# A selective-scan layer on eight cores: the scan over the state divided by delta, exponents formed by TensorE

## The edit

The kernel scans h/delta in place of h. With g = h/delta the recurrence is g_t = exp(A delta_t + ln delta_{t-1} - ln delta_t) g_{t-1} + B_t, so the second operand of a scan is B itself, and the sum over the states is multiplied by delta once per tile. A scan now covers 8 channels times 16 states in its 128 partitions, so one SBUF tile holds B for all scans of a chunk. The exponents are formed on TensorE from rows of delta and of its logarithm, each split into a high and a low bf16 part: these rows go through DRAM once per tile to be laid out anew (three writes and two reads of 0.5 MB or less in place of the loads of B), and two bf16 matmuls over 64 rows give the exponents of a pair in two PSUM banks. ScalarE then takes exp of 1024 columns at a time into SBUF. GpSimd multiplies by B as before and forms one difference per tile (the low parts). The sums use selection matrices in place of the identity. PSUM is now two banks of exponents, one of sums and five (was three) for the dense products. The order of the dense work and of ScalarE's work within a slot is new.

```diff
-        def times_b(g, p):                                       # VectorE
-                dve.tensor_tensor(out=s_bd[p % 2][:],
-                                  in0=p_dl[:].unsqueeze(1).to_broadcast([128, 2, TC]),
-                                  in1=s_B[p][:], op=OP.mult).then_inc(v_bd, 1)
         def scans(g, p, both=(0, 1)):
...
                 dve.tensor_tensor_scan(
-                    out=h_of(g, p)[:, j, :], data0=p_a[(g * N + n) % 3][:],
-                    data1=b_of(g, p, j), initial=s_state[:, i:i + 1],
+                    out=h_of(g, p)[:, j, :], data0=dec_of(P)[:, j, :],
+                    data1=s_brep[g // KE % 2][:],
+                    initial=s_state[:, i:i + 1],
                     op0=OP.mult, op1=OP.add).then_inc(v_scan, 1)
+        def times_delta(g):
+            w.wait_ge(pe_sum, (g + 1) * NP)
+            dve.scalar_tensor_tensor(out=p_Y[:], in0=s_f[:, g % 3], scalar=TINY, in1=p_Y[:],
+                                     op0=OP.add, op1=OP.mult).then_inc(v_dm, 1)
-        def times_b(g, p):                                       # GpSimd
-                pool.tensor_tensor(out=b[:],
-                                   in0=s_dl[g % 2][:].unsqueeze(1).to_broadcast([128, 2, TC]),
-                                   in1=s_B[p][:], op=OP.mult).then_inc(g_b, 1)
+        def split(g):
+            w.wait_ge(a_cast, g + 1)
...
+            pool.tensor_tensor(out=sp[:, 2:4, 1:TC + 1], in0=delta_log(g % 3),
+                               in1=sp[:, 0:2, 1:TC + 1], op=OP.subtract).then_inc(g_split, 1)
         def times_h(g, p):
...
-            pool.tensor_tensor(out=s_hb[q % 2][:], in0=h_of(g, p)[:], in1=s_B[p][:],
+            pool.tensor_tensor(out=s_hb[P % 3][:], in0=h_of(g, p)[:],
+                               in1=s_brep[g // KE % 2][:].unsqueeze(1).to_broadcast([128, 2, TC]),
                                op=OP.mult).then_inc(g_hb, 1)
+        def exponents(P):                                        # TensorE
+            g, p = P // NP, P % NP
...
+            for b in range(2):
+                rows = slice(64 * b, 64 * b + 64)
+                i = mm(p_e[:, b * TC:(b + 1) * TC], s_wx[g % 2][rows, p * 128:(p + 1) * 128],
+                       s_x[rows, g % 2, p, :], True, True)
+            i.then_inc(pe_e, 1)
         def state_sum(g, p):
...
-            mm(p_Y[:], s_identr[:], hb[:, 0, :], False, False)
-            mm(p_Y[:], s_identr[:], hb[:, 1, :], False, p == NP - 1).then_inc(pe_sum, 1)
+            mm(p_Y[:], pair_sel(g, p, 0), hb[:, 0, :], p == 0, False)
+            mm(p_Y[:], pair_sel(g, p, 1), hb[:, 1, :], False, p == NP - 1).then_inc(pe_sum, 1)
-        def decay(g, n):                                         # ScalarE
-            act.activation(p_a[(g * N + n) % 3][:], s_dl[g % 2][:], AF.Exp,
-                           scale=s_A[:, i:i + 1]).then_inc(a_exp, 1)
+        def decay(P):
+            w.wait_ge(pe_e, P + 1)
+            if P >= 3:
+                w.wait_ge(v_scan, 2 * P - 4)
...
+            act.activation(flat(dec_of(P)), p_e[:], AF.Exp).then_inc(a_exp, 1)
-        def delta_psum(g):
-            act.activation(p_dl[:], s_dl[g % 2][:], AF.Copy).then_inc(a_dlp, 1)
+        def delta_log_of(g):
+            act.activation(s_f[:, 3], s_f[:, g % 3], AF.Ln, bias=s_tiny[:]).then_inc(a_ldl, 1)
+        def delta_high(g):
+            act.activation(s_sp[g % 2][:, 0:2, 1:TC + 1], delta_log(g % 3), AF.Copy
+                           ).then_inc(a_cast, 1)
+        def rows_out(g):                                         # DMA queue
+            sync.dma_start(out=rows[:, 0:4], in_=sp[:, :, 1:TC + 1]).then_inc(d_rows, 16)
+            sync.dma_start(out=rows[:, 4:8:2], in_=sp[:, 0:4:2, 1:TC + 1]).then_inc(d_rows, 16)
+            sync.dma_start(out=rows[:, 5:8:2], in_=sp[:, 1:4:2, 0:TC]).then_inc(d_rows, 16)
+        def rows_in(g):
+            for b in range(2):
+                sync.dma_start(out=s_x[64 * b:64 * b + 64, g % 2], in_=rows_of(g)[:, 8 * b:8 * b + 8, :]
+                               ).then_inc(d_x, 16)
-ND = 3
+ND = 5
-    p_a = [psum(f"p_a{i}") for i in range(3)]
-    p_dl = psum("p_dl")
+    p_e = psum("p_e", 2)
```

More of the change, by code:

```diff
@@ L24 @@
 TILES = NCH * KE
-ND = 3
+ND = 5
+GROUPS = 2 * NP
+TINY = 2.0 ** -60
+PACE = 50
 LAST = NCH - 1
@@ L35, in live @@
     return 0 <= c < NCH
[L38 to L60, removed]
 def jobs_of(c, m):
     jobs = []
[L66 to L74, removed]
+    ahead = live(c + 1) and 4 <= m <= 11
@@ L75, in jobs_of @@
+    behind = live(c - 1)
+    e = 2 * m - 8
     if live(c + 1) and m == 12:
         jobs += [("xp", c + 1)]
[L77 to L84, removed]
+    if live(c + 1) and m == 13:
+        jobs += [("xb", c + 1)]
@@ new lines, in jobs_of @@
+    if ahead:
+        jobs += [("u", c + 1, e), ("u", c + 1, e + 1)]
+    if behind and 1 <= m <= 3:
+        jobs += [("out", c - 1, m - 1, 0), ("out", c - 1, m - 1, 1)]
+    if behind and m == 4:
+        jobs += [("out", c - 1, 3, 0)]
+    if behind and m in (6, 7):
+        jobs += [("x1t", c - 1, k) for k in range(4 * m - 24, 4 * m - 20)]
+    if behind and 8 <= m <= 11:
+        jobs += [("k", c - 1, 2 * m - 16)]
+    if behind and m >= 12:
+        jobs += [("r", c - 1, m - 12, 0)]
+    if ahead:
+        jobs += [("conv", c + 1, e), ("conv", c + 1, e + 1)]
@@ L85, in jobs_of @@
+    if behind and m == 4:
+        jobs += [("out", c - 1, 3, 1)]
     if 0 <= c * KE + m + 1 < TILES:
         jobs += [("z", c * KE + m + 1)]
-    if live(c + 1) and 4 <= m <= 11:
-        jobs += [("conv", c + 1, 2 * m - 8), ("conv", c + 1, 2 * m - 7)]
+    if live(c + 1) and m == 13:
+        jobs += [("xt", c + 1)]
+    if behind and 8 <= m <= 11:
+        jobs += [("k", c - 1, 2 * m - 15)]
+    if behind and m >= 12:
+        jobs += [("r", c - 1, m - 12, 1), ("v", c - 1, m - 12, 0), ("v", c - 1, m - 12, 1)]
@@ L231, in build_program @@
     d_wk = [sem("d_wk0"), sem("d_wk1")]
-    d_xd = sem("d_xd")
-    d_dtin = sem("d_dtin")
-    d_B = [sem(f"d_B{p}") for p in range(NP)]
+    d_rows_in = sem("d_rows_in")
+    d_keep_wx = [sem("d_keep_wx0"), sem("d_keep_wx1")]
+    d_wx = [sem("d_wx0"), sem("d_wx1")]
+    d_carry_in = [sem("d_carry_in0"), sem("d_carry_in1")]
+    d_carry_out = [sem("d_carry_out0"), sem("d_carry_out1")]
+    d_rows = sem("d_rows")
+    d_x = sem("d_x")
+    d_wko = sem("d_wko")
     d_state = [sem(f"d_state{p}") for p in range(NP)]
@@ L336, in v_w, with dec_of, pair_sel, delta_log @@
     def v_w(c, q):
-        return s_wk[q % 2][:] if c < LAST or q < 2 else flat(s_hb[q - 2][:]).bitcast(BF16)
+        return s_wk[q % 2] if c < LAST or q < 2 else flat(s_hb[q - 2][:]).bitcast(BF16)
     def h_of(g, p):
         return s_h[(g * NP + p) % 4]
[L342 to L354, removed]
+    def dec_of(P):
+        return s_dec[:, P % 3]
+    def pair_sel(g, p, j):
+        k = 8 * j + p
+        off = 14 + k % 2 - k
+        return s_sel[:, k % 2, off:off + 128]
+    def delta_log(i):
+        return s_f[:, i:4:3 - i][:, 0:2]
+    def rows_of(g):
+        return dl_rows[g % 2].rearrange("r (j h) t -> (r j) h t", h=GROUPS)
     def first_w(e):
@@ new lines, in keep_wx, with carry_in @@
+        def keep_wx(i):
+            w.wait_ge(v_wx, i + 1)
+            sync.dma_start(out=wx_bf[:, i * 4096:(i + 1) * 4096], in_=flat(s_x[:, i % 2])
+                           ).then_inc(d_keep_wx[i % 2], 16)
+        def carry_in(g):
+            if g >= 2:
+                w.wait_ge(d_rows, 48 * (g - 1))
+            if g >= KE:
+                w.wait_ge(d_carry_out[g % 2], 16 * ((g - KE) // 2 + 1))
+            else:
+                w.wait_ge(v_pre, 1)
+            sync.dma_start(out=s_sp[g % 2][:, 1:4:2, 0:1], in_=s_lc[:, g % KE, :].unsqueeze(2),
+                           allow_slow_non_contiguous=True).then_inc(d_carry_in[g % 2], 16)
@@ new lines, in rows_in @@
+        def rows_in(g):
+            w.wait_ge(d_rows, 48 * (g + 1))
+            for i in range(2):
+                w.wait_ge(d_keep_wx[i], 32)
+            if g >= 2:
+                w.wait_ge(pe_e, NP * (g - 1))
+                w.wait_ge(d_wx[g % 2], g // 2 * 16)
+            for b in range(2):
+                sync.dma_start(out=s_x[64 * b:64 * b + 64, g % 2], in_=rows_of(g)[:, 8 * b:8 * b + 8, :]
+                               ).then_inc(d_x, 16)
+            sync.dma_start(out=s_wx[g % 2][:], in_=wx_bf[:, g % KE * 1024:(g % KE + 1) * 1024]
+                           ).then_inc(d_wx[g % 2], 16)
@@ L538, in slot @@
             if 0 <= c - 1 < LAST:
-                if m <= 3:
+                if m in (0, 2):
                     if m:
-                        w.wait_ge(*full("out", c - 1, m - 1, 1))
+                        w.wait_ge(*full("out", c - 1, 0, 1))
                     elif c >= 2:
@@ L597, in slot @@
                 sync.dma_start(out=prep_dst(m), in_=prep_buf(m)).then_inc(d_prep_out[m % 2], 16)
+        for i in range(4):
+            keep_wx(i)
         for c, m in SLOTS:
```

(250 more changed lines are left out.)

395 lines of the change are left out of this document (175 added, 220 removed).

## The program it belongs to

```python
# per sequence: x [4096, 1024], D_INNER = 2048 channels, D_STATE = 16 states
u, z  = split(x @ in_proj_w.T)
u     = silu(causal_conv4(u))
x_dbl = u @ x_proj_w.T                       # 17 numbers per step
dt_in, Bmat = x_dbl[:, :1], x_dbl[:, 1:]     # B [t, 16]
delta = softplus(dt_in * dt_w + dt_b)        # [t, 2048]
A     = -exp(A_param)                        # [2048, 16]
h_t   = exp(A * delta_t) * h_{t-1} + delta_t * B_t     # [2048, 16]
y_t   = sum_n(h_t * B_t)
y     = (y + u * D_param) * silu(z)
x1    = layernorm(x + y @ out_w.T + out_b)
# then a feed-forward part on x1: r = sigmoid(mix_r @ W_r), k = relu(mix_k @ W_k)^2,
# out = layernorm(x1 + r * (k @ W_v))
```

## Where the time went without the edit

| | before |
|---|---|
| time, median of 3 | 3605.35 us |
| the profiled execution, span | 3594.2 us (slowest of 8 cores; 3581.0 to 3594.2) |
| VectorE busy | 3375.3 us, 94% |
| GpSimd busy | 3374.0 us, 94% |
| ScalarE busy | 2550.7 us, 71% |
| TensorE busy | 2520.2 us, 70% |
| mean granted TensorE clock, per core | 0.840 to 0.850 of full speed |
| DMA | 316.05 MB, mean 88 GB/s |

### Its profile

The page is one execution under the profiler, slowest core; times in us unless marked ns, Lnnn a source line. Parts: engine busy times, 40 slices in busy tenths (PEclk is TensorE's granted clock), DMA queues, the critical chain, the costliest instruction groups (busy, mean ns, idle before and its releaser), DMA issues.

```text
span 3594.2 us, 52506 instructions; the slowest of 8 cores (3581.0 to 3594.2 us)
## 1 busy us (share of the span) xinstructions
PE 2520.2 (70%) x11503; PEld 1360.9 (38%) x11648; DVE 3375.3 (94%) x3366; ACT 2550.7 (71%) x4132; POOL 3374.0 (94%) x1536
## 2 busy tenths in 40 slices
PE   5456647777676876678767786767867777666786
PEld 2122214334442354334433344433534335332455
DVE  2999999999999999999999999999999999999975
ACT  3778775777767777677777777677776777666754
POOL 1999999999999999999999999999999999999980
PEclk9567657899888997889978898889988799777898
DMA  6654433222432224222341324413242232311132
GB/s 113 160 120 101 105 99 85 51 72 85 140 72 55 72 85 131 64 69 73 104 118 49 83 69 112 113 37 96 67 145 67 51 92 79 127 60 46 61 109 80
DMA packets 381541, 316.05 MB, mean 88 GB/s; under 512 B 274968, under 2 KB 301476, under 8 KB 372976
## 3 DMA queue, kind: packets, MB, share of 16 engines
q1 hardware_dynamic: 366896, 285.29, 28.0%
q0 software_dynamic: 14336, 27.40, 5.4%
HBM read 306.79 MB, written 42.75 MB: 97 GB/s over the span
## 4 chain that ended last, share of the span: by engine, by line
DVE 29%; issue 26%; POOL 17%; ACT 13%; PE 10%; DMA 3%; DVEq 1%; SPq 1%; ACTq 0%; POOLq 0%
DVE s_hall L1176 22%; POOL s_hb L1379 12%; PE p_d L608 7%; ACT p_a L848 6%; DVE s_bd L1156 5%; POOL s_bp L1370 4%; PE p_Y L608 3%; ACT L848 2%; DMA s_state<-s_hall 2%; ACT s_dl L858 1%; DVEq L109 1%; DVE s_stat L1218 1%; POOL s_bp L1367 1%; ACT s_kk L1001 0%; ACT s_x1T L957 0%
## 5 line engine op out<-in xcount | busy, mean ns | idle before, releaser
L1379 POOL TENSOR_TENSOR s_hb<-s_hall,s_B 128x1024 fp32r<-128x1024 f32 x1024 | 2403.0, 2381 | 95.3 <-DVE s_hall L1176 67.3
L848 ACT ACTIVATE p_a<-s_dl,s_A 128x512 f32<-128x512 f32 x2048 | 1400.5, 688 | 649.4 <-DVE s_hall L1176 646.4
L1176 DVE TENSOR_TENSOR_SCAN s_hall<-p_a,s_state,s_bd 128x512 f32<-128x512 f32 x1224 | 1482.7, 1260 | 11.6 <-ACT p_a L848 5.8
L608 PE MATMUL p_Y<-s_hb,s_identr 128*128 128x512 f32 x2048 | 894.0, 523 | 738.2 <-POOL s_hb L1379 737.4
L1176 DVE TENSOR_TENSOR_SCAN s_hall<-p_a,s_state,s_bp 128x512 f32<-128x512 f32 x824 | 994.0, 1259 | 16.0 <-ACT p_a L848 11.7
L1370 POOL TENSOR_TENSOR s_bp<-s_dl,s_B 128x1024 f32<-128x1024 f32 x384 | 914.9, 2383 | 0.1
L608 PEld LDWEIGHTS p_Y<-s_hb,s_identr 128*128 128x128 f32 x2048 | 388.1, 226 | 1081.3 <-issue 1053.4
L1156 DVE TENSOR_TENSOR s_bd<-p_dl,s_B 128x1024 f32<-128x1024 f32 x584 | 692.2, 1203 | 49.0 <-ACT p_dl L869 48.8
L608 PE MATMUL p_d<-s_xbf,s_wz 128*128 128x512 bf16 x960 | 329.6, 449 | 18.2 <-DMA s_wz<-win_bf 8.8
L608 PE MATMUL p_d<-s_wb,s_u 128*128 128x256 bf16 x1856 | 276.2, 302 | 0.0
L608 PE MATMUL p_d<-s_xbf,s_win 128*128 128x512 bf16 x851 | 243.8, 426 | 42.9 <-ACT s_sz L898 19.9
(11 more groups left out here) (115 smaller groups left out, 2318.4 us busy)
## 6 DMA issues: line engine op xcount, KB each, us to landing
s_wz<-win_bf SPq DMA_DIRECT2D x128, 256.0 KB, 2.9
s_B<-xd_row SPq DMA_DIRECT2D x64, 512.0 KB, 5.6
s_wb<-wout_bf SPq DMA_DIRECT2D x29, 1024.0 KB, 5.7
s_win<-win_bf SPq DMA_DIRECT2D x112, 256.0 KB, 5.0
s_wk<-wk_bf SPq DMA_DIRECT2D x56, 512.0 KB, 4.4
s_wb<-wr_bf SPq DMA_DIRECT2D x28, 1024.0 KB, 5.1
s_wk<-wv_bf SPq DMA_DIRECT2D x30, 512.0 KB, 5.8
s_state<-s_hall SPq DMA_DIRECT2D x896, 1.0 KB, 1.9
```

The costliest lines, as they stand in the source:

```text
L608: return pe.matmul(out, lhsT, rhs, start=first, stop=last, skip_group_check=True)
L848: act.activation(p_a[(g * N + n) % 3][:], s_dl[g % 2][:], AF.Exp, scale=s_A[:, i:i + 1]).then_inc(a_exp, 1)
L1176: dve.tensor_tensor_scan(out=h_of(g, p)[:, j, :], data0=p_a[(g * N + n) % 3][:], data1=b_of(g, p, j), initial=s_state[:, i:i + 1], op0=OP. ...
L1379: pool.tensor_tensor(out=s_hb[q % 2][:], in0=h_of(g, p)[:], in1=s_B[p][:], op=OP.mult).then_inc(g_hb, 1)
```

## Expected

The prediction took VectorE and GpSimd to bound the kernel before, and TensorE to be fullest after. 3605 us less 294 (128 slots times 2.3) plus 25 at the start gave 3336, so about 3340 us, range 3120 to 3820.

## Measured

Slower: a run takes 52.7% more time than it did.

The changed kernel takes 5509.8 us (5507.51 to 5512.15, 4 runs) against 3609.65 us (3603.86 to 3617.22, 4 runs) for the kernel before on the same chip: the ratio is 1.527, with a 95% interval of 1.5235 to 1.53. It is slower by 1900 us. All eight cores agree (5458.7 to 5510.6 us), so this is no matter of one core or one die.

The account below looks back on a forecast made before the run.

Parts of the forecast that it names:

- about 21 us: VectorE's work per slot: 25.8 us less 5.4 for the products delta*B, plus about 0.7 for one product by delta.
- 21.4 us: GpSimd's work per slot: eight products of 2.38 us plus a split of the same size, from 26.1 us before.
- The rival: Scans with both inputs in SBUF and GpSimd exclude each other: slot 40.8 us, time 5460 us; slower in all 0.39.
- about 23.5: TensorE's mean work per slot in us: 19.1 plus up to 4.7 for 16 added matmuls, making it the fullest engine.
- near 19: ScalarE's work per slot in us, expected to stay about as before (19.3).
- predicted 25: Estimated us lost ahead of the first scan, from forming the new weight rows on VectorE.
- 24 us a slot: Steady slot, from 26.3 us before: TensorE's about 23.5 plus waits between four nearly full engines; 294 us back over 128 slots.

## Looking back

### Why the prediction was wrong

The prediction was 3340 us, within 3120 to 3820, with 0.57 on faster; 5509.8 us were measured for 3609.65 before, slower by 53%.

**The main cause.** The changed kernel's scans read the decay and B both from SBUF, and such a scan and a GpSimd product that reads SBUF exclude each other. Before, the decay came from PSUM. A scan went from 1.21 to 2.19 us of busy time, 2012 us over 2048 scans. With B of the scans read from a PSUM bank and nothing else changed but one dense bank fewer, scans took 1.26 us again in the mean and the kernel 4142.5 us: 1367 of the 1900 us came back. Giving up the dense bank alone changed nothing (5503.7 us). And in the kernel before, one decay buffer of three put into SBUF made every third scan slow (2.31 and 2.94 us, the others at 1.25) and the kernel 4409.8 us long, with not one instruction more. Where an operand lies is enough, on the old kernel and on the new. And in the changed kernel's trace the scans that started with no GpSimd operation under way took 1.25 us in the median, the 1056 that started behind one 3.29.

**The step that failed** is the one that gave VectorE "about 21 us" and GpSimd "21.4 us" of work in a slot (one tile of 128 channels over 512 steps, 128 in all) side by side: it kept the scan at the 1.21 us that it has with its decay in PSUM, and put the wait of the two for each other at nothing. The prediction had written the other case down: if the two exclude each other, a slot is 16 x 1.21 + 9 x 2.38 = 40.8 us and the time 5460 us. Measured were slots of 41.5 us and 5510 us. The rival was right to 1%, and slower in all had 0.39. That its sum came so close is in part luck, as two errors cancel: a pair of scans and a product took 4.40 us and not 4.80, since a little of them does overlap, and VectorE waited 4.1 us a slot for the tile's sums, which the sum did not hold.

Was there evidence before? The trace of the kernel before could not show an exclusion, as no VectorE operation in the steady stage had two SBUF inputs. But that itself was odd: ScalarE spent 128 copies of 0.58 us and a whole PSUM bank on a second copy of delta, from which VectorE's products read while GpSimd's read the one in SBUF. A rule with a mechanism beside a kernel that is built around it deserved more than 0.39. The Trainium skill, page "SBUF — State Buffer", section "Who interferes with whom", has that rule: a VectorE instruction with two SBUF inputs contends with a GpSimd instruction that reads SBUF, and the port pair that they share is an exclusive lock, so that issue order decides who blocks. This case's traces agree, for scans, with exceptions: in the old kernel with one decay buffer in SBUF, a scan that started 0.16 us behind a GpSimd product of 2.36 us took 3.28 us, about the rest of the product and its own time. But one scan took 8.68 us there, and three products that started after it were done before it.

**The loads of the engines came out near what was forecast.** With B of the scans in PSUM, per slot in the mean of sixteen steady ones: TensorE 24.1 us (predicted about 23.5), VectorE 21.3 (about 21), GpSimd 20.8 (21.4; the forming of the low parts takes 2.08 us and not 2.38), ScalarE 18.3 (near 19). The first scan starts at 108 us for 88 us, 20 us later (predicted 25).

**The slot made of them was a second miss.** "24 us a slot" came from the fullest engine plus half a microsecond for the waits between the engines. With B of the scans in PSUM a slot is 31.4 us, 5 us more than the 26.3 before, and the kernel is slower by 15% even so. VectorE is idle 7.6 us a slot (976.7/128) before the one product by delta, which sits between the scans of the next tile and waits for all eight sums of the last. In the program's order for TensorE those sums lie behind dense work and exponents, and TensorE is idle 4 us a slot (503 us over the run) for weights. 419 us of that are for weights whose loads are issued only after the last scan's state is saved.

What was tried on this second loss gave little. Two of those loads issued earlier took their wait away and 73 us off the time (4069.6 us, where the kernel before took 3618.2), as waits for other loads grew. Half of the terms of two of the dense products left out on top of that gave nothing (4113.0 us). What the remaining 450 us are made of is open. The way of the exponents' rows through DRAM is a candidate: the load queue waits 398 us for it, and no run took it away. The same queue waits 1197 us for scans whose state it saves.

### What to carry to other kernels

Before moving an operand between SBUF and PSUM, ask whether VectorE and GpSimd run side by side there, and how many tensors in SBUF VectorE's instruction then has: here two were enough to put 2.19 us in place of 1.21, one was not. When the sum of two engines' busy times per stage, and not the larger of them, would give the time, look at the shortest and the longest duration of one instruction: here the same minimum with a long tail was waiting, not slowness, and sorting the instructions by what the other engine did at their start showed it. And the fullest engine's work is only the least that a slot can take: it was nearly the whole slot in the kernel before (26.1 of 26.3 us), but 24.1 of 31.4 us in the new layout with B in PSUM, where the engines wait for each other in a ring.

### What the runs showed of the hardware that was not expected

- The exclusion reaches GpSimd too: its products took 2.93 us for 2.38 in the mean, the ones behind a running scan 3.1 us, the ones ahead of it 2.35. In the changed kernel the two mostly take turns. In the old one with a decay buffer in SBUF GpSimd did not always give way: ten of 682 scans took over 3.6 us, one 8.68, while product after product took its usual 2.35.
- The pointer operand of the scan (the state carried in, one column of SBUF) does not make it wait for GpSimd when only one of its tensors lies in SBUF: in the kernel before and in the one with B in PSUM such scans take 1.26 us beside GpSimd, none over 1.29.
- TensorE's granted clock was lower in the slower kernels: 0.77 in the changed kernel, 0.74 to 0.77 in the old one with the SBUF buffer, against 0.84 to 0.85 in the profiled execution before. But it does not go by the kernel alone: seven executions of the kernel before, beside the one with the SBUF buffer, had 0.75 to 0.85 core by core. No run tried what lowers it.
